# Splitting the sum of messages between the two halves of a layer, and waiting for a bias bank by bank

**Profile.** The page is one execution under the profiler, slowest core; times in us unless marked ns, Lnnn a source line. Parts: engine busy times, 40 slices in busy tenths (PEclk is TensorE's granted clock), DMA queues, the critical chain, the costliest instruction groups (busy, mean ns, idle before and its releaser), DMA issues.

```text
span 588.0 us, 7080 instructions
## 1 busy us (share of the span) xinstructions
PE 518.7 (88%) x2545; PEld 423.5 (72%) x2545; DVE 453.0 (77%) x695; ACT 373.0 (63%) x392; POOL 189.6 (32%) x155
## 2 busy tenths in 40 slices
PE   4866598798999999999999999999998769999995
PEld 3643476586887787787778778778787547888884
DVE  7977835389779878978978887987986687777575
ACT  1623436389887987987987988898885622533340
POOL 2317527724435634733743653500000010000001
PEclk9878598797999999999999999999998869999998
DMA  8911036513223323322422422401402935665301
GB/s 245 271 25 36 2 120 190 183 48 104 82 83 123 100 78 107 116 79 90 139 66 81 143 71 82 134 0 50 183 1 78 335 90 155 194 214 170 111 32 37
DMA packets 38510, 65.41 MB, mean 111 GB/s; under 512 B 11156, under 2 KB 19608, under 8 KB 38488
## 3 DMA queue, kind: packets, MB, share of 16 engines
q1 hardware_dynamic: 28888, 33.66, 18.3%
q0 software_dynamic: 9600, 31.46, 17.9%
HBM read 63.54 MB, written 1.57 MB: 111 GB/s over the span
## 4 chain that ended last, share of the span: by engine, by line
PE 38%; DVE 24%; ACT 22%; issue 11%; POOL 2%; DMA 2%; DVEq 0%; ACTq 0%; SPq 0%
PE pg L1079 7%; PE pc L903 5%; DVE pre L1338 5%; ACT t L574 4%; ACT t L576 4%; ACT t L572 4%; PE pb L1055 4%; PE pa L1055 4%; ACT h_hi L583 3%; DVE t L1307 3%; DVE m_lo L1329 3%; ACT t L552 2%; PE pg L915 2%; ACT m_hi L590 2%; POOL edge_rows L445 2%
## 5 line engine op out<-in xcount | busy, mean ns | idle before, releaser
L445 POOL DMA_INDIRECT edge_rows<-xs_rows,idx_rows x60 | 78.8, 1313 | 134.2 <-PE pa L884 107.5
L903 PE MATMUL pc<-w_hi,h_hi 128*128 128x512 f32 x232 | 93.4, 403 | 3.0 <-DVE pre L1338 3.0
L903 PE MATMUL pc<-w_lo,h_hi 128*128 128x512 f32 x232 | 91.5, 395 | 0.0
L903 PE MATMUL pc<-w_hi,h_lo 128*128 128x512 f32 x232 | 91.5, 395 | 0.0
L445 POOL DMA_INDIRECT edge_rows<-xd_rows,idx_rows x60 | 75.4, 1256 | 19.4 <-issue 18.0
L464 POOL TENSOR_TENSOR rstd<-var_eps,minus_half 128x1 f32<-128x1 f32 x6 | 4.9, 808 | 202.3 <-DVE var_eps L1487 202.3
L574 ACT ACTIVATE t<-t 128x1024 f32<-128x1024 f32 x62 | 65.4, 1054 | 4.7 <-DVE t L1301 3.8
L576 ACT ACTIVATE t<-t 128x1024 f32<-128x1024 f32 x62 | 65.8, 1061 | 2.0
L552 ACT ACTIVATE t<-pre 128x1024 f32<-128x1024 f32 x30 | 31.8, 1060 | 53.1 <-DVE pre L1338 53.1
L915 PE MATMUL pg<-m_hi,ohd 128*128 128x512 f32 x120 | 48.4, 403 | 13.9 <-DVE m_lo L1329 13.9
L1297 DVE TENSOR_SCALAR t<-t 128x1024 f32<-128x1024 f32 x62 | 43.0, 693 | 20.3 <-ACT t L552 19.6
(11 more groups left out here) (308 smaller groups left out, 1200.2 us busy)
## 6 DMA issues: line engine op xcount, KB each, us to landing
fw_raw<-in_L_ffn_W_dram SPq DMA_DIRECT2D x16, 1024.0 KB, 7.2
w_sb<-in_L_gnn_W_dram SPq DMA_DIRECT2D x2, 2048.0 KB, 10.1
ea_raw<-in_edge_attr_dram SPq DMA_DIRECT2D x4, 512.0 KB, 7.9
fb_rows<-in_L_ffn_b_dram SPq DMA_DIRECT2D x8, 256.0 KB, 6.0
w_sb<-in_L_gnn_weight_dram SPq DMA_DIRECT2D x1, 1024.0 KB, 8.8
w_raw<-in_L_gnn_W_dram SPq DMA_DIRECT2D x1, 1024.0 KB, 8.1
w_sb<-in_L_gnn_W_dram SPq DMA_DIRECT2D x1, 1024.0 KB, 11.3
edge_rows<-xs_rows,idx_rows POOLq DMA_INDIRECT x60, 3.8
```

The lines of the kernel that those rows point to most:

```text
L445: pool.indirect_dma_start(edge_rows[:, s % 2, which, t, :], None, (xs_rows, xd_rows)[which][:, :], bass.IndirectOffsetOnAxis(idx_rows[:, w ...
L903: last = pe.matmul(dest[:, j, :], a[:, parity, k, at], b[:, k, :], start=n == 0, stop=n == 3 * DC - 1)
```

**Old kernel.**

| what | value |
|---|---|
| median of three runs | 590.0 us |
| the profiled execution's own time | 589.99 us |
| its span in the profile | 588.0 us, so 2 us lie around it |
| PE busy | 518.7 us, 88% of the span |
| PEld busy | 423.5 us, 72% |
| DVE busy | 453.0 us, 77% |
| ACT busy | 373.0 us, 63% |
| POOL busy | 189.6 us, 32% |
| the chain that ended last, by engine | PE 38%, DVE 24%, ACT 22%, issue 11% |
| steps 2 to 13 of the edge loop | 152.36 to 406.88 us of the span |
| step 14 and the last group, to the last matmul of the sum | 406.88 to 448.57 us |

**Reference program.**

```python
def mish(x):
    return x * jnp.tanh(jax.nn.softplus(x))
src, dst = (edge_index[0], edge_index[1])
edge_feat = jnp.concatenate([x[src], x[dst], edge_attr], axis=-1)
h = mish(edge_feat @ W1 + b1)            # layer 1: 8192 edges x 512
messages = mish(h @ W2 + b2)             # layer 2: 8192 edges x 512
agg = jax.ops.segment_sum(messages, dst, num_segments=x.shape[0])   # sum into 256 nodes
u = mish(jnp.concatenate([x, agg], axis=-1) @ W3 + b3)
out = u @ W4 + b4
y = x + out                              # then a layer norm
```

**Patch.** TensorE: `sum_messages` is taken apart into `sum_half`. Within a step the order was layer 2 first half, both halves of the sum, layer 2 second half, layer 1. Now it is layer 2 first half, sum of the first half, layer 2 second half, sum of the second half, layer 1. `layer2` waits for each of the two banks by itself: `with_bias` raises `l2["pre"]` after each addition, and the counts are doubled.

VectorE: `with_bias(s, 0)` stands at the head of a step instead of fourth, `low2(s-1, 1)` ahead of `finish1(s+1, 0)` instead of behind it, and `with_bias(s, 1)` ahead of `finish2(s, 0)`. ScalarE: `high2(s-1, 1)` stands ahead of the two quotients of layer 1 instead of between them. In `first` steps nothing moves.

```diff
             def exp2(s, half, first=False):
                 if not first:
                     act.wait_ge(l2["lo"], 2 * s + half - 1)
-                exp(l2, t2, pre2[:, half], 2 * s + half, half, l2["pre"])
+                act.wait_ge(l2["pre"], 4 * s + 2 * half + 2)
+                act.activation(t2[:, half], pre2[:, half], ACT.Exp).then_inc(l2["exp"], 1)
...
                 exp1(s + 1, 1)
-                quotient(l1, t1, 2 * s + 2, 0)
                 if not first:
                     high2(s - 1, 1, at == "second")
+                quotient(l1, t1, 2 * s + 2, 0)
                 quotient(l1, t1, 2 * s + 3, 1)
...
-                elif not first:
-
-                    pe.wait_ge(l2["pre"], 2 * s + half)
                 dest = l2_banks(s, half)
                 for j in range(2):
+                    if not first:
+
+                        pe.wait_ge(l2["pre"], 4 * s + 2 * half + j - 1)
...
+            def sum_half(s, parity, half, first=False):
+                if half == 0:
+
+                    pe.wait_ge(ohd_ready, s + 1)
+                pe.wait_ge(l2["lo"], 2 * s + half + 1)
+                for j in range(2):
+                    for n in range(NC):
+                        for part in (m_hi, m_lo):
+                            last = pe.matmul(pg[:, n, :], ohd[:, parity, 2 * half + j, n * P:(n + 1) * P], part[:, half, j, :],
+                                             start=first and half == 0 and j == 0 and part is m_hi, stop=False)
+                if half == 1:
+                    last.then_inc(agg_done, 1)
...
                 layer2(s, parity, 0, first)
                 if not first and not second:
-                    sum_messages(s - 1, 1 - parity)
+                    sum_half(s - 1, 1 - parity, 0)
                 layer2(s, parity, 1, first)
+                if not first and not second:
+                    sum_half(s - 1, 1 - parity, 1)
...
                 for j in range(2):
-                    done = dve.tensor_tensor(pre2[:, half, j, :], source[:, j, :], b2_rows[:, :], ALU.add)
-                done.then_inc(l2["pre"], 1)
+                    dve.tensor_tensor(pre2[:, half, j, :], source[:, j, :], b2_rows[:, :], ALU.add).then_inc(l2["pre"], 1)
...
             def step(s, parity, at=None):
                 first = at == "first"
-                if at == "second":
+                if not first:
                     with_bias(s, 0)
-                cap1(s + 1, 1)
-                finish1(s + 1, 0)
-                if not first:
+                cap(l1, t1, 2 * s + 3, 1)
+                if first:
+                    square(l1, t1, 2 * s + 3, 1)
+                    finish1(s + 1, 0)
+                    with_bias(s, 0, True)
+                else:
+                    square(l1, t1, 2 * s + 3, 1)
                     low2(s - 1, 1)
-                if at != "second":
-                    with_bias(s, 0, first)
+                    finish1(s + 1, 0)
                 finish1(s + 1, 1)
                 cap2(s, 0)
                 dst_onehots(s, parity, at in ("first", "second"))
                 low1(s + 1, 1 - parity, 0)
                 low1(s + 1, 1 - parity, 1)
-                if at in ("first", "second"):
-                    with_bias(s, 1, first)
-                final = at == "no layer 1 after"
-                if final:
-                    with_bias(s, 1)
+                with_bias(s, 1, first)
                 finish2(s, 0)
-                if at not in ("first", "second", "no layer 1 after"):
-                    with_bias(s, 1)
                 cap2(s, 1)
                 low2(s, 0)
```

More of the change, by code:

```diff
@@ L905, in layer2 @@
                 last.then_inc(l2["psum"], 1)
+            def sum_half(s, parity, half, first=False):
[9 more added lines that the diff above has]
+                    last.then_inc(agg_done, 1)
             def sum_messages(s, parity, first=False):
-                pe.wait_ge(ohd_ready, s + 1)
                 for half in range(2):
[L911 to L917, removed]
+                    sum_half(s, parity, half, first)
             def step(s, parity, more=True, first=False, second=False):
@@ L985, in _ @@
             pe.wait_ge(zT_ready, NC)
-            pe.wait_ge(l2["pre"], 2 * NS - 2)
+            pe.wait_ge(l2["pre"], 4 * NS - 4)
             update_of_z(0)
@@ L1291, in _, with cap, square @@
                 dve.tensor_tensor(xd_lo[:, c, :], pg[:, c, :], xd_hi[:, c, :].bitcast(F32), ALU.subtract).then_inc(xw_lo, 1)
-            def cap(layer, t, u, half, final=False):
+            def cap(layer, t, u, half):
                 dve.wait_ge(layer["exp"], u + 1)
                 dve.tensor_scalar(t[:, half], t[:, half], EXP_CAP, None, ALU.min).then_inc(layer["cap"], 1)
[L1298 to L1302, removed]
+            def square(layer, t, u, half):
+                dve.wait_ge(layer["cap"], u + 1)
+                dve.scalar_tensor_tensor(out=t[:, half], in0=t[:, half], scalar=2.0, in1=t[:, half],
+                                         op0=ALU.add, op1=ALU.mult).then_inc(layer["square"], 1)
             def finish(layer, t, pre, u, half):
@@ L1311, in cap1 @@
                 cap(l1, t1, 2 * s + half, half)
+                square(l1, t1, 2 * s + half, half)
             def cap2(s, half, final=False):
-                cap(l2, t2, 2 * s + half, half, final)
+                cap(l2, t2, 2 * s + half, half)
+                if final:
+                    square(l2, t2, 2 * s + half, half)
             def finish1(s, half):
@@ L1378, in step @@
                 low1(s + 1, 1 - parity, 1)
-                if at in ("first", "second"):
-                    with_bias(s, 1, first)
-                final = at == "no layer 1 after"
-                if final:
-                    with_bias(s, 1)
+                with_bias(s, 1, first)
                 finish2(s, 0)
-                if at not in ("first", "second", "no layer 1 after"):
-                    with_bias(s, 1)
                 cap2(s, 1)
                 low2(s, 0)
-                if not final:
+                if at != "no layer 1 after":
                     cap1(s + 2, 0)
```

**Estimate beforehand.** The prediction took a round of VectorE and ScalarE to set the loop's step, with TensorE waiting in it. Gains of 0.6 + 15.84 - 0.4 = 16.0 us took 590.0 to 574.0 us, range 569 to 582.

**Effect.** Change in run time: -3.1%.

The changed kernel takes 570.1 us (569.75 to 571.53) where the kernel before took 590.0 beside it: a ratio of 0.9687, with a 95% interval from 0.9658 to 0.9715. The forecast was 574.0 with a range from 569 to 582. In the later series, beside the experiments, the kernel before had medians of 588.0 to 589.0, so the gain is about 18 us and the 590.0 was on the high side.

The account below looks back on a forecast made before the run.

Parts of the forecast that it names:

- The bound of the kernel before, a round of VectorE and ScalarE: Edge loop: a 21.38 us round of VectorE and ScalarE sets the step, and TensorE waits in it.
- Step of 19.89 us, twelve of them, 15.84 us: Steps 2 to 13: each takes TensorE's own 19.89 us, 238.68 instead of 254.52 us, a gain of 15.84 us.
- Step 1: 0.6 us: Step 1, layer 2's second half: with a wait for each bank it starts one addition, 0.6 us, earlier.
- The 2.8 us: Step 1, layer 2's second half: a further gain of 2.8 us if the clock stayed up, left out of the sum.
- Step 14: -0.4 us: Step 14: a new wait of 1.8 us for layer 1's low part ahead of the last group, 0.4 us lost.
- Rival 1: Loop: the round of VectorE and ScalarE stays a little too long, steps of 20.4 us, 580 us; chance 0.13.
- Rival 2: Loop: TensorE's wait only moves, to the bias or layer 1's low part; steps of 21.3 us, 590 us; chance 0.04.
- Rival 4: Steps 2 to 13: with no pause left the clock could fall; at 0.86, steps of 23.1 us, 613 us; chance 0.03.
- Rival 3: Loop: TensorE works below 19.89 us, down to the round of 19.1; 9 us more gain, 565 us; chance 0.05.

Follow-up runs that it names:

- bias1_back: Changed kernel with, in the loop, VectorE making layer 2's second-half bias behind `finish2(s, 0)` again; 587.3 us, ratio 0.998.
- light: Changed kernel with one of layer 2's three products left out for all groups but the last; 560.5 us, ratio 0.952.
- split_only: Changed kernel with VectorE's and ScalarE's old orders put back, the split sum and the wait per bank kept; 587.0 us, ratio 0.997.
- unsplit: Changed kernel with TensorE making both halves of the sum before layer 2's second half again; 628.0 us, ratio 1.067.
- both_banks: Changed kernel with layer 2 waiting for both additions of the bias again; 571.1 us, ratio 0.971.
- both_gains: Changed kernel with step 1's sum half between layer 2's halves and, in the loop, the first bias behind cap, square and `low2`; 570.7 us, ratio 0.969.

**Why the prediction came out as it did.**

- **The bound of the kernel before, a round of VectorE and ScalarE.** Borne out: with the split in place, the order alone brings the step from 21.26 to 20.48 to 19.87, and the chain after holds TensorE only. But what breaks the round was named by half: the prediction gave the first bias's move towards the head as the reason, and with that move, but not the second bias's, the step is still 21.07 (`bias1_back`). The second bias ahead of `finish2(s, 0)` was needed as well; the prediction had it only as an item in its list of the new round.
- **Step of 19.89 us, twelve of them, 15.84 us.** Measured 19.87 and 16.12, the forecast's main term. The counted times hold up in the earlier trace rows's successor above. The step of TensorE starts at 167.41 + 4 x 19.87 = 246.89, the first bank's addition ends at 252.71 + 0.68 = 253.39, 6.5 us into it (counted 6.4); `low2` ends at 257.20, 10.3 (counted 10.0, asked for at 12.8); `low1` ends at 263.43, 16.5 (counted 16.4).
- **Step 1: 0.6 us. This is the step that failed**: it gave 3.3. The wait per bank shortened the wait by the 0.6 that were counted, but the prediction held that TensorE would still go on after the fall of the clock. It did not fall: the 24 matmuls of layer 2's second half took 138.66 - 133.10 = 5.56 us instead of 8.27. The 2.8 us were named and put aside, from one row of one execution; the seven executions with this wait show that it could go either way, and five of them kept the clock. Even the two that lost it gained 1.9 us and not 0.6.
- **Step 14: -0.4 us.** The new wait is there, 1.54 us instead of 1.8, at a clock of 1.00, and the step is 0.21 us longer.
- **The rest of the distance from 574.0 to 570.1** is 1.5 us ahead of step 1, less 0.6 behind step 14: parts that the change does not touch.
- **Rival 1** (the round a little too long) did not come about, but `light` shows how near it was: 19.20 against 19.87. **Rival 2** (the wait only moves) is what `split_only` and `bias1_back` do. **Rival 4** (no pause, lower clock) went the other way: the stretch with no pause has 1.00, and it was `unsplit`, with a pause of about 2.6 us in each step, that lost its clock in eleven steps of twelve.
- **Rival 3** (TensorE below 19.89) fell. The round of the other engines is 19.20 by `light`, so it left 0.67 us a step, and TensorE took 19.87 with weight loads busy for 16.84 of them. The rule of the Trainium skill, "Perfetto Trace Analysis", section "Identifying the Most-Contended Engine", that the busy share of weight loads (beside the share of peak arithmetic that is reached) tells better than that of matmuls how near TensorE is to its limit, would have left 3 us here; in this loop the trace sides with the matmuls' starts.

What stays open: why the same wait of 2.36 us holds the clock in one execution and loses it in another, and why a pause of 2.65 us left it up in one step of `unsplit` and not in the others.

**What to carry to other kernels.**

Where no engine is full, look for the chain from one wait to its next copy: if the bottleneck engine has no line in it, the step is a round of other engines, and what counts is the order of the operations on that round, tried one by one, since nearly all of the gain can need one line that gives half of it by itself, and the split that suggests itself can carry nothing alone. A move pays only down to the next bound, which can be measured beforehand by a kernel that takes work from the engine that is to become the bound. And an edit that removes a wait early in a pipeline has to be followed one step further: the engine that now comes earlier may meet the next wait there.

**What the runs showed of the hardware.**

- A pause of TensorE costs more than its length. Beside the 0.3 us of lost overlap, pauses of 2.98 us (kernel before), 2.97 (`both_banks`), 2.56 to 2.65 (`unsplit`, eleven steps of twelve), 2.20 (`bias1_back`, ahead of the last group) and 1.96 (`both_gains`) were followed by a stretch at 1.2 GHz; the pauses of 0.27 to 1.54 us shown above were not, and those of about 2.36 only in two of seven executions. In `light` a pause of 2.50 us, which ended at 265.93, kept the clock, and one of 2.48 us lost it a step later.
- The fall may come when the pause is over: in `unsplit` TensorE went on at 160.78 and its matmuls slowed down only at about 161.9. In that kernel this costs 21.77 - 20.2 = 1.6 us of busy time in the step shown, more than the 1.1 us of wait that the kernel before had in a step.
